# Two constant fills on GpSimd moved from the first norm to behind the roots of block 1

**Profiler page.** The page is one execution under the profiler, slowest core; times in us unless marked ns, Lnnn a source line. Parts: engine busy times, 40 slices in busy tenths (PEclk is TensorE's granted clock), DMA queues, the critical chain, the costliest instruction groups (busy, mean ns, idle before and its releaser), DMA issues.

```text
span 117.9 us, 3096 instructions; the slowest of 8 cores (116.0 to 117.9 us)
## 1 busy us (share of the span) xinstructions
PE 101.2 (86%) x1250; PEld 56.1 (48%) x1252; DVE 64.6 (55%) x269; ACT 74.0 (63%) x93; POOL 23.8 (20%) x26
## 2 busy tenths in 40 slices
PE   5899778896989999899999899999899987859940
PEld 1244425543445556446456546465545453315830
DVE  5599878678687346178346151243902037884630
ACT  4012633336998888898888898888899993003200
POOL 8849380003540003500003500000000000130000
PEclk9999999999999999999999999999999999997699
DMA  1499600215777186000086000059200000000010
GB/s 54 90 165 252 213 0 0 52 52 96 172 159 161 31 204 139 4 0 8 13 191 155 2 6 0 12 101 204 50 0 0 6 0 6 0 0 0 0 37 16
DMA packets 6947, 7.81 MB, mean 66 GB/s; under 512 B 1028, under 2 KB 5524, under 8 KB 6932
## 3 DMA queue, kind: packets, MB, share of 16 engines
q1 hardware_dynamic: 6644, 7.47, 28.0%
q10 hardware_dynamic: 288, 0.14, 0.4%
HBM read 2.73 MB, written 0.13 MB: 24 GB/s over the span
## 4 chain that ended last, share of the span: by engine, by line
PE 43%; ACT 21%; DVE 19%; POOL 6%; DMA 4%; issue 3%; DVEq 0%; POOLq 0%
ACT probs L405 19%; PE ps L543 16%; PE ps L527 11%; PE ps L629 4%; DMA cols<-columns_dram 4%; PE ps L560 3%; PE ps L465 3%; POOL pair_root L323 3%; POOL small L323 3%; DVE sp_tm L704 2%; PE ps L459 2%; DVE h_tm L701 2%; DVE junk L917 1%; DVE junk_dve L707 1%; PE ps L635 1%
## 5 line engine op out<-in xcount | busy, mean ns | idle before, releaser
L405 ACT ACTIVATE probs<-ps 128x1024 f32<-128x1024 f32 x64 | 62.0, 1022 | 10.2 <-PE ps L527 9.8
L543 PE MATMUL ps<-probs,V_op 128*32 128x256 f32 x512 | 34.3, 385 | 1.4 <-ACT probs L405 0.6
L527 PE MATMUL ps<-Q_op,K_op 32*128 32x256 f32 x512 | 23.8, 301 | 2.8 <-ACT probs L405 1.8
L527 PEld LDWEIGHTS ps<-Q_op,K_op 32*128 32x128 f32 x512 | 17.7, 183 | 16.5 <-issue 13.7
L424 PE MATMUL ps<-ones_bf 128*128 128x512 bf16 x72 | 19.4, 411 | 3.1 <-DVE ones_bf L666 1.5
L543 PEld LDWEIGHTS ps<-probs,V_op 128*32 128x32 f32 x512 | 13.4, 109 | 13.3 <-ACT probs L405 3.7
L424 PEld LDWEIGHTS ps<-ones_bf 128*128 128x128 bf16 x74 | 7.2, 103 | 12.0 <-POOL tail_small L346 2.4
L323 POOL TENSOR_TENSOR small<-small,half 128x4 f32<-128x4 f32 x4 | 4.0, 1008 | 34.9 <-DVE small L713 34.9
L346 POOL TENSOR_TENSOR tail_small<-tail_small,half 128x2 f32<-128x2 f32 x1 | 0.8, 801 | 36.0 <-DVE tail_small L945 36.0
L770 DVE COPY V_op<-ps 128x256 f32<-128x256 f32 (+1 forms) x7 | 3.2, 460 | 8.3 <-PE ps L465 8.3
L323 POOL TENSOR_TENSOR pair_root<-pair_in,half 128x8 f32<-128x8 f32 x4 | 6.5, 1636 | 4.5 <-DVE pair_in L728 4.5
(11 more groups left out here) (144 smaller groups left out, 106.5 us busy)
## 6 DMA issues: line engine op xcount, KB each, us to landing
K_op<-k_parts SPq DMA_DIRECT2D x24, 128.0 KB, 2.9
x_tm<-x_dram SPq DMA_DIRECT2D x4, 256.0 KB, 4.9
K_op<-k_parts SPq DMA_DIRECT2D x3, 256.0 KB, 3.8
Q_op<-q_parts SPq DMA_DIRECT2D x8, 64.0 KB, 2.6
wmod_sb<-wmod_dram SPq DMA_DIRECT2D x1, 256.0 KB, 5.8
K_op<-k_parts SPq DMA_DIRECT2D x4, 64.0 KB, 3.6
w_att_sb<-w_att_dram SPq DMA_DIRECT2D x1, 192.0 KB, 5.1
wg_f<-wgt_dram SPq DMA_DIRECT2D x1, 192.0 KB, 3.7
```

Of the source, the lines that this page charges most:

```text
L405: act.activation(probs[:, j % PROBS, :], score_slot(j), ACT.Exp).then_inc(S["exped"], 1)
L527: ins = pe.matmul(score_slot(2 * pair + i // 2)[:, i % 2, QT * k:QT * (k + 1)], K_op[rows, b, g, P * (t + k):P * (t + k + 1)], Q_op[rows, ...
L543: ins = pe.matmul(sums(g)[32 * i:32 * (i + 1), :], V_op[:, kt, VW * h:VW * h + 32], probs[:, (2 * pair + i // 2) % PROBS, at:at + QT], sta ...
```

**Starting point.**

| from the profile of before | value |
|---|---|
| PE, DVE, ACT, POOL busy | 86%, 55%, 63%, 20% |
| span of the cores | 116.0 to 117.9 us |
| exponentials (L405) | 64 of 1022 ns; the first starts at 27.71 us |
| ACT L367, copy of the transposed norm | 9.68 us, 0.47 us long |
| ACT L370, squares of two tiles and their sums | 11.39 to 12.09 us |
| DVE L713, start of block 0's root | 12.33 us |
| DVE L684, statistics of block 1's tokens | 12.41 us, 0.87 us for four |
| DVE L746, scaling of block 1's vectors | 32.21 us, 0.87 us for four |
| DVE L689 and L692, moments of blocks 2 and 3 | 32.99 to 33.83 us |
| PE L459, first transposes of block 1 | 33.71 us, 0.44 us for two |

**Reference program.**

```python
def _log_map_approx(x, y):
    y = _project_static(y)                      # clip to +-8, y0 = sqrt(1 + sum of squares)
    xy = _inner_static(x, y)
    xy = jnp.minimum(xy, -(1.0 + EPS))[..., None]
    d = jnp.maximum(jnp.arccosh(jnp.maximum(-xy, 1.0 + EPS)), 0.001)
    dirv = y + xy * x
    dn = jnp.sqrt(jnp.maximum(_inner_static(dirv, dirv), EPS))[..., None]
    return d * dirv / (dn + EPS)
...
h = _layernorm(x, axis=-1) * (1 + ca) + sa
v = _log_map_approx(mu, h)
q, k, vv = v @ Wq.T, v @ Wk.T, v @ Wv.T         # split into 16 heads of 8
g_x = _dynamic_metric(h, mu, W1, b1, W2, b2)    # two tanh layers on the norm of the queries
sc = jnp.einsum('bhqd,bhkd->bhqk', q * g_x, k) / sqrt(8)
out = softmax(sc) @ vv                          # then Wo, gate, a second norm and a gated MLP
```

**Patch.** The two fills of `k_parts[:, 1:NB, ...]` leave their place behind the first reciprocal root and the cast of `hs_bf`, and come behind `roots(1)`. The DMA queue of SyncE waits for them later: ahead of the key loads of blocks 1 to 3, and no more ahead of the loads of block 0's other groups.

```diff
@@ -277,12 +277,12 @@
             sp.wait_ge(S["shift_ready"], 1)
             sp.dma_start(plain(Q_op[ONE:P:RT, :, 0, :]), plain(shift_one)).then_inc(S["shift_in"], 16)
-            sp.wait_ge(S["parts_set"], 2)
             for g in range(1, NG):
                 load_q(g)
                 load_k(0, g, slice(0, BT), K_loaded[0][g])
             for dst, src in ((wg_i, wgt), (wu_i, wut), (wd_i, wdt)):
                 sp.dma_start(dst, src).then_inc(S["ffn_in"], 16)
+            sp.wait_ge(S["parts_set"], 2)
             for b in range(1, NB):
@@ -330,12 +330,12 @@
             pool.tensor_copy(hs_bf[:, 0:H], hs_sb).then_inc(S["hs_ready"], 1)
-            pool.memset(plain(k_parts[:, 1:NB, ONE, :]), 1.0).then_inc(S["parts_set"], 1)
-            pool.memset(plain(k_parts[:, 1:NB, ONE + 1, :]), 0.0).then_inc(S["parts_set"], 1)
             pool.memset(plain(shift_none), 0.0).then_inc(S["none_ready"], 1)
             roots(0)
             power(RSTD_1 + 1, rstd[:, tiles(1)], vare[:, tiles(1)], mhalf[:, 0:TPB])
             roots(1)
+            pool.memset(plain(k_parts[:, 1:NB, ONE, :]), 1.0).then_inc(S["parts_set"], 1)
+            pool.memset(plain(k_parts[:, 1:NB, ONE + 1, :]), 0.0).then_inc(S["parts_set"], 1)
             power(RSTD_REST + 1, rstd[:, 2 * TPB:NT], vare[:, 2 * TPB:NT], mhalf[:, 0:2 * TPB])
```

**After the run.** Run time went up by 2.8%.

The changed kernel is slower: 123.06 us median of 6 runs (121.78 to 123.73) against 119.58 us for the kernel before (119.17 to 121.04, 6 runs), a ratio of 1.0275 with a 95% interval of 1.0227 to 1.0323. That is 3.3 us by the ratio, and outside the range that was forecast. The ratio compares only executions that are not slowed on one die, the medians take in all of them, so the two do not quite agree. In the profiled executions the cores' spans lie between 115.8 and 121.7 us; before they lay between 116.0 and 117.9 us.

A forecast was written before the change was run, and what follows sets the result against it. With the fills gone from block 0, VectorE's chain was taken to set the pace there. A gain of 1.4 us and a loss of 1.8 us in block 1 sum to +0.4 us; forecast 119.8 us, range 118.4 to 120.5.

The forecast's parts named there:

- gain of 1.4 us: Block 0's norm: without the fills, about 1.4 of 1.6 us reach its root and everything behind, first scores included.
- loss of 1.8 us in block 1: Block 1: the first transposes' copy ends near 36.85 us, so TensorE and the exponentials slip by about 1.8 us.
- the held clip: Block 0's clip, 2.11 us for two calls, is held until GpSimd's fills end; without them about 0.5 us.
- the held small operation: Block 1, behind the roots: the small operation at 31.50 us may be held until the moved fills end at 34.05 us.
- the forecast slip of 2.55 us: Block 1: VectorE's chain from roots to vectors slips by 2.55 us if the small operation is held too.
- just in time: Ahead of block 1: the second block of tokens should land just in time; no size given.
- The other side: Block 1: nothing in its chain is held under the fills, the gain stays and the time is 118.1 us.

The follow-up runs named there:

- The first half of the change alone: The changed kernel without GpSimd's two fills, ScalarE writing the same constant rows in two idle stretches: 119.33 us, ratio 0.9986.

**Why the prediction missed: one mechanism right, two terms wrong.**

The forecast was 119.8 us, no change in the main (118.4 to 120.5 us), from a gain of 1.4 us in the first norm and a loss of 1.8 us in block 1; that sum, +0.4 us on 119.49 us, is 119.9 us, not 119.8. The kernel took 123.06 us, 3.3 us more than before by the ratio of 1.0275.

**The main cause.** GpSimd's two fills, moved behind the roots of block 1, hold VectorE's next operation of one form (TENSOR_SCALAR, SBUF to SBUF) until both have ended: it takes 2.55 us instead of 0.16 us. The vectors of block 1 come 2.36 us later, TensorE stands at their transposes and the exponentials behind it: ScalarE waits 1.93 us or more on every core ahead of its ninth exponential, where it waited 0.35 us. On three of eight cores TensorE's granted clock then falls to its lower level, which costs 0.9 to 1.2 us more, and the kernel ends with its slowest core. Shown by runs: the kernel before with the fills made a second time behind the roots of block 1 took 122.84 us; the changed kernel with the fills where they are, but with VectorE's operations there taking two tensors from SBUF, took 119.07 us; with the fills given to ScalarE, 119.33 us.

**Right: the held clip.** The prediction read the clip of block 0, 2.11 us for two calls, as held by the fills and expected about 0.5 us without them. It measured 0.49 us, and on the slowest core the root of block 0 started 1.19 us behind the clip's start, where on the slowest core before it had started 2.69 us behind it: up to the root the gain is there.

**Right: the held small operation.** A small operation that adds a constant to the root was expected to be held until the fills end. It was, on all eight cores: it took 2.55 or 2.56 us. What the chain behind it loses is less than the forecast slip of 2.55 us, as 0.16 us of that is the operation's own time: the scaling of the vectors started 2.36 us later behind it. (The fills' forecast end, 31.39 + 2.69, is 34.08 us, not 34.05.) The copy of the first transposes was forecast to end 1.8 us later than its readers' old start; the exponentials slipped by 1.94 - 0.35 = 1.6 us. The Trainium skill (SBUF — State Buffer, "Who interferes with whom") says that VectorE in a two-port mode and GpSimd exclude each other, and that an operation with two tensors in SBUF meets only a GpSimd operation that reads. The traces agree on both for the fills, which only write: 2.55 us in the one form, 0.15 us in the other. They do not bear it out for GpSimd's power (below).

**Wrong: the gain of 1.4 us.** The step that failed is that the gain at the root reaches "everything behind it, the first scores too", the second block of tokens landing "just in time". That was read from one core, the slowest of the profile before, where VectorE did not wait for them; four of the other seven waited 0.64 to 1.28 us in that same execution. With the clip freed, four cores waited 1.73 to 2.22 us, and the latest first exponential stayed at 28.99 us (28.95 us before), although the earliest came 1.3 us sooner (26.02 against 27.29 us). The two latest cores lost the gain to TensorE's clock as well: one of them had the root's first result 0.30 us earlier than the same core before, but keys and values of block 0 took 1.79 and 1.92 us in place of 1.02 and 1.05 us at the lower clock, behind a gap of 2.17 us, and its first exponential came 0.71 us later. The first half of the change alone (fills on ScalarE) had a ratio of 0.9986 (0.9951 to 1.0021): nothing. With the fills kept in the new place but not in VectorE's way (its operations there taking two tensors), and the tokens' load issued three loads earlier as well, seven cores ended at 114.0 to 115.0 us and one at 117.8 us, which waited 2.39 us for a weight matrix and then ran at the lower clock. No gain was measured for the kernel (119.89 us, median of 4 scattered runs).

**Missing: the clock.** No term stood for what TensorE's idle time does to its clock. On the slowest core of the profiled run the granted clock was 0.60 and 0.54 in the two stretches of 2 us behind the gap of 1.64 us, and 16 matmuls that take 1.07 us took 1.94 us. With seven matmuls of ones put into that gap, no core's clock fell there, every core lost 1.6 us and none more, and the kernel took 121.59 us (ratio 1.0147, 1.0047 to 1.0246). So of some 3.3 us about half is the wait and the rest mostly the clock, with the split in the kernel's time known only roughly. In keeping with this, the mean granted clock of the slowest core was 0.956 to 0.966 in the six executions of the changed kernel, and 0.976 or more in 32 of the kernel before; that mean takes in every low stretch, those ahead of block 1 and behind the attention too.

**The other side.** The prediction's strongest way to another result was that nothing in block 1 would be held, since small VectorE operations run unhindered under GpSimd's power function. They do, in the profile before:

```profile
16.28 1.01 POOL L323 TENSOR_TENSOR small<-small,mhalf 128x4 f32<-128x4 f32 x1
...
16.43 0.16 DVE L734 TENSOR_SCALAR small<-pair_root 128x4 f32<-128x4 f32 x1
```

But a fill is not a power, and under the fills it was held in full. By the rule of the Trainium skill named above the power would have held it too; here the measured 0.16 us decides, as far as the profile's rough spans of GpSimd can be trusted. Why the power did not hold the operation is not shown.

**What to carry to other kernels.**

Place a GpSimd fill by what VectorE does under it, not by GpSimd's own idle time: a long fill behind a root that VectorE waits for falls on the chain that the root releases. A delay that opens a gap on TensorE can cost more than its length, as the clock may fall behind it, and a kernel on many cores pays for the worst of them. Before counting a gain ahead of the first loads' consumers, read every core for what it waits for next: freed time on most cores is worth nothing if the slowest one stands at a DMA or runs at the lower clock.

**What was not expected of the hardware.**

- One operation on 4 columns waited through two fills in a row, 2.55 us where one fill is 1.38 us long: it did not get in between them, in any of the eight cores.
- GpSimd's power function on 4 columns, 1.01 us long, did not hold an operation of the same form (0.16 us under it).
- The same gap did not have the same effect on every core: behind 1.64 to 1.67 us of idle time on TensorE the granted clock fell on three of eight cores of the changed kernel and stayed at 1.00 on the other five. With the fills made twice it fell on five of eight, and stayed on one behind 1.67 us and on two behind 1.53 and 1.12 us. What decides it is open.
- The wait for the same 256 KB of tokens differed from 0 to 2.22 us between the cores of one execution.
